# Two rounds of dense groups ahead of the edge steps, and the source relu ahead of the destination root, in a graph-network kernel

**Profiler page.** The page is one execution under the profiler, slowest core; times in us unless marked ns, Lnnn a source line. Parts: engine busy times, 40 slices in busy tenths (PEclk is TensorE's granted clock), DMA queues, the critical chain, the costliest instruction groups (busy, mean ns, idle before and its releaser), DMA issues. The chain is left out here.

```text
span 3424.1 us, 32062 instructions
## 1 busy us (share of the span) xinstructions
PE 1773.0 (52%) x7516; PEld 1253.8 (37%) x7615; DVE 1882.3 (55%) x6697; ACT 671.4 (20%) x1283; POOL 2420.1 (71%) x2387
## 2 busy tenths in 40 slices
PE   0594986751455356666444666644456665443000
PEld 0241433321333235554333555533345554332000
DVE  7763854442666465445666444466644446666331
ACT  0231333320111112222111222211112221111000
POOL 8777777777666326776776777677767776774776
PEclk9997997865666666777777667777767777775555
DMA  5786885321333535443432444343334332221110
GB/s 178 188 269 179 251 258 158 102 86 33 108 108 99 188 128 160 141 141 97 110 86 82 123 139 149 117 105 86 86 89 123 115 105 72 61 62 53 46 46 19
DMA packets 345177, 406.13 MB, mean 119 GB/s; under 512 B 120639, under 2 KB 188188, under 8 KB 344348
## 3 DMA queue, kind: packets, MB, share of 16 engines
q1 hardware_dynamic: 221200, 266.26, 25.3%
q10 hardware_dynamic: 48524, 88.23, 7.3%
q0 software_dynamic: 75264, 49.58, 7.1%
HBM read 266.41 MB, written 183.65 MB: 131 GB/s over the span
## 5 line engine op out<-in xcount | busy, mean ns | idle before, releaser
L1384 POOL DMA_INDIRECT wide<-dst_rows,lidx x744 | 759.3, 1021 | 350.4 <-issue 225.6
L1396 POOL DMA_INDIRECT gath<-msg_rows,addr_i x600 | 614.5, 1024 | 220.7 <-issue 195.1
L1636 PE MATMUL bank<-ident,vr 128*128 128x128 f32 (+1 forms) x392 | 98.3, 400 | 447.4 <-DVE vr L827 447.4
L1431 ACT ACTIVATE lns<-lns,const 128x8 f32<-128x8 f32 (+1 forms) x255 | 75.8, 297 | 1257.4 <-DVE lns L810 1257.4
L965 DVE SCALAR_TENSOR_TENSOR vr<-vr,keep,gath 128x64 f32<-128x64 f32 x597 | 171.5, 287 | 223.2 <-DMA gath<-msg_rows,addr_i 204.4
L1348 POOL DMA_INDIRECT slot_rows<-wide,addr_i x200 | 206.4, 1032 | 110.9 <-issue 55.6
L1411 POOL DMA_INDIRECT out_dram<-vr,last_i x200 | 207.1, 1036 | 98.3 <-issue 60.7
L949 DVE TENSOR_TENSOR ring_d<-bank,inv 128x256 f32<-128x256 f32 x186 | 78.3, 424 | 310.3 <-PE bank L1803 307.2
L1791 PE MATMUL bank<-ident,wide 128*128 128x128 f32 x372 | 86.3, 374 | 298.8 <-DMA wide<-dst_rows,lidx 286.6
L1340 POOL DMA_INDIRECT rec<-node_table,srci x200 | 194.8, 974 | 63.8 <-issue 63.8
L1636 PEld LDWEIGHTS bank<-ident,vr 128*128 128x128 f32 (+1 forms) x392 | 70.4, 208 | 461.1 <-DVE vr L827 455.7
(11 more groups left out here) (279 smaller groups left out, 4382.9 us busy)
## 6 DMA issues: line engine op xcount, KB each, us to landing
xr<-in_x_dram SPq DMA_DIRECT2D x101, 256.0 KB, 5.6
node_hid<-aT ACTq DMA_DIRECT2D x97, 256.0 KB
tile_w<-rel_all SPq DMA_DIRECT2D x248, 97.5 KB
rel_w<-tile_w SPq DMA_DIRECT2D x93, 260.0 KB
wide<-slot_rows SPq DMA_DIRECT2D x93, 256.0 KB
msg_rows<-ring_d SPq DMA_DIRECT2D x93, 256.0 KB, 4.3
xr<-node_hid SPq DMA_DIRECT2D x87, 256.0 KB
out_dram<-orow SPq DMA_DIRECT2D x87, 256.0 KB
```

The lines of the kernel that those rows point to most:

```text
L1384: pool.indirect_dma_start(out=wide_flat[b][:, k * D:(k + 1) * D], out_offset=None, in_=dst_rows[l][:, :], in_offset=bass.IndirectOffsetOnA ...
L1396: pool.indirect_dma_start(out=gath[b][:, k * D:(k + 1) * D], out_offset=None, in_=msg_rows[:, :], in_offset=bass.IndirectOffsetOnAxis(ap=a ...
L1636: ins = pe.transpose(dest[:, j * p:(j + 1) * p], rows[0:p, j * P:(j + 1) * P], ident[0:p, 0:p])
```

**Old kernel.**

| what | value |
|---|---|
| median of three runs | 3425.1 us |
| profiled execution, and its span | 3425.84 us, 3424.1 us |
| GpSimd busy | 2420.1 us, 71% |
| VectorE, TensorE (matmul), ScalarE busy | 55%, 52%, 20% |
| granted TensorE clock, mean of the span | 0.726 |
| chain that ended last | GpSimd 24%, issue 8%; next VectorE, DMA and TensorE, 1% each |
| scatters into slots (L1348), 200 of them | 1032 ns mean, 0.30 us issue ahead of most |
| gathers of the first four slots | end at 1226.9 us |
| load of `agg` (L1226), 6400 KB | issued 1259.5, 19.9 us to landing |
| GpSimd busy from 1301.4 to 1560.0 | 199.1 of 258.6 us, with 0.30 us of issue ahead of each gather of 1.0 |

**Task.**

```python
neigh = segment_sum(h[src], dst, N)
y = relu(((1 + eps) * h + neigh) @ W1 + b1) @ W2 + b2
y = relu((y - mean(y)) * rsqrt(var(y) + 1e-5) * gamma + beta)      # batch norm over all nodes
x1 = layernorm(x + (h + y))                                        # h is x
# three layers: per (node, relation) mean of the sources' rows, times the relation's matrix,
# plus the node's row times the root matrix; relu between the layers
h = relu(rgcn(x1, w0)); h = relu(rgcn(h, w1)); g = rgcn(h, w2)
out = layernorm(x1 + g)
```

**Change tried.** Of the 11 dense groups ahead of the layers, eight are taken out of the rounds behind the edge steps and made a stage of their own, `early`, in two rounds of four, on every engine between the batch statistics and the first edge step. Three groups are left behind the edge steps, in one round, and the two rounds behind `slots_ready` are gone. In an edge step ScalarE does the source relu before the root (Sqrt) of the destination's variance. SyncE loads for the next edge step but one before it stores the rows of the present one, and it issues the first edge loads once the early rounds' sums are read. The functions `dense_x1`, `dense_sum`, `dense_out`, `dense_y`, `turn_x1`, `root_0` to `root_2`, `copy_x1` and `root_relus` move up unchanged, except that `dense` takes the stage as an argument.

```diff
 MIXED = L * STEPS
-DENSE_ONLY = GD - MIXED
-FIRST = dict(dense=MIXED, mix=0)
+EARLY = 2 * U
+DENSE_ONLY = GD - MIXED - EARLY
+FIRST = dict(early=MIXED, dense=MIXED + EARLY, mix=0)
...
-        size = dict(edge=2 * GE, dense=DENSE_ONLY, mix=MIXED, fin=GE)
+        size = dict(early=EARLY, edge=2 * GE, dense=DENSE_ONLY, mix=MIXED, fin=GE)
...
 # VectorE
+            def dense(stage, i, us):
+                dense_x1(stage, i, us)
+                dense_out(stage, i, us)
+            rounds(dve, EARLY, U, lambda i, us: dense("early", i, us))
+
             dve.wait_ge(tab_out, 16 * 2)
             for g in range(GE):
                 edge(g)
...
-            dense(*dense_rounds[0])
+            dense("dense", *dense_rounds[0])
...
             for i, us in dense_rounds[1:]:
-                dense(i, us)
+                dense("dense", i, us)
...
 # SyncE
+            rounds(sp, EARLY, U, lambda i, us: load_nodes("early", i, us))
+            sp.wait_ge(S["v2_ready"], at("v2_ready", "early", U + EARLY))
             for g in range(2):
                 load_edge(g)
             for g in range(GE):
-                store_edge(g)
                 if g + 2 < GE:
                     load_edge(g + 2)
+                store_edge(g)
...
 # ScalarE
+            rounds(act, EARLY, U, lambda i, us: dense("early", i, us))
+
             for g in range(GE):
                 d, s = 2 * g, 2 * g + 1
                 u = s % U
                 act.wait_ge(src_turned, g + 1)
                 act.activation(xT[u][:, :], bank[2 * u][:, :], ACT.Copy).then_inc(src_copied, 1)
-                root_std("edge", "var_ready", "std_ready", d // U, [(d % U, P)], 0)
                 act.wait_ge(src_hid, g + 1)
                 act.activation(aT[u][:, :], bank[2 * u + 1][:, :], ACT.Relu, bias=b1c[:, 0:1],
                                scale=eps1[:, 0:1]).then_inc(src_relu, 1)
+                root_std("edge", "var_ready", "std_ready", d // U, [(d % U, P)], 0)
                 root_std("edge", "var_ready", "std_ready", s // U, [(u, P)], 0)
...
 # TensorE
+            rounds(pe, EARLY, U, lambda i, us: dense("early", i, us))
             for g in range(GE):
```

More of the change, by code:

```diff
@@ L329, in build @@
         per_group = {
-            "y_ready": ["edge", "dense"],
-            "v_ready": ["edge", "dense"],
+            "y_ready": ["edge", "dense", "early"],
+            "v_ready": ["edge", "dense", "early"],
             "v_final": ["fin"],
[L333 to L337, removed]
+            "v_stats": ["edge", "dense", "early", "fin"],
+            "x1_ready": ["edge", "dense", "early", "fin"],
+            "x1_turned": ["dense", "early"], "x1_copied": ["dense", "early"], "r0_ready": ["dense", "early"], "r0_relu": ["dense", "early"],
+            "r1_ready": ["dense", "early"], "r1_relu": ["dense", "early"], "r2_ready": ["dense", "early"],
+            "v2_ready": ["dense", "early"], "v2_stats": ["dense", "early"], "out_ready": ["dense", "early"],
         }
-        size = dict(edge=2 * GE, dense=DENSE_ONLY, mix=MIXED, fin=GE)
+        size = dict(early=EARLY, edge=2 * GE, dense=DENSE_ONLY, mix=MIXED, fin=GE)
         def in_turn(stages):
@@ L353, in build @@
         plan = {k: [(s, size[s]) for s in in_turn(v)] for k, v in per_group.items()}
-        ln_stages = in_turn(["edge", "dense", "fin"])
+        ln_stages = in_turn(["early", "edge", "dense", "fin"])
         plan["ln_step"] = [(s, 4 * norms(s)) for s in ln_stages]
@@ L358, in build @@
         for k, c in (("ln2_step", 4), ("var2_ready", 1), ("std2_ready", 1)):
-            plan[k] = [(s, c * norms(s)) for s in in_turn(["dense"])]
+            plan[k] = [(s, c * norms(s)) for s in in_turn(["early", "dense"])]
         for u in range(U):
-            plan[f"loaded{u}"] = [("edge", 16 * uses("edge", u) * (1 + is_dst(u))), ("dense", 32 * uses("dense", u)),
+            plan[f"loaded{u}"] = [("early", 32 * uses("early", u)), ("edge", 16 * uses("edge", u) * (1 + is_dst(u))), ("dense", 32 * uses("dense", u)),
                                   ("mix", 32 * uses("mix", u))]
-            plan[f"stored{u}"] = [("edge", 16 * uses("edge", u) * is_dst(u)), ("dense", 16 * uses("dense", u))]
+            plan[f"stored{u}"] = [("early", 16 * uses("early", u)), ("edge", 16 * uses("edge", u) * is_dst(u)), ("dense", 16 * uses("dense", u))]
             plan[f"x1_loaded{u}"] = [("fin", 16 * per_buffer(GE, U, u))]
@@ L855, in edge @@
                 dve.tensor_copy(wide[b][:, :, D:WD], rec[:, g * T:(g + 1) * T, :]).then_inc(wide_ready, 1)
[L856 to L861, removed]
             def dense_x1(stage, i, us):
@@ L868, in dense_sum @@
                 for u, p in us:
-                    sm = f"stored{u}" if stage == "dense" else f"out_stored{u}"
+                    sm = f"out_stored{u}" if stage == "mix" else f"stored{u}"
                     dve.wait_ge(S["r2_ready"], nth("r2_ready", stage, i, u))
@@ L878, in dense_out @@
                 layer_norm(stage, i, us, orow, st2, lns2, lnb2, LN2)
-            def dense(i, us):
-                dense_x1("dense", i, us)
-                dense_out("dense", i, us)
+            def dense(stage, i, us):
+                dense_x1(stage, i, us)
+                dense_out(stage, i, us)
+            rounds(dve, EARLY, U, lambda i, us: dense("early", i, us))
+            dve.wait_ge(tab_out, 16 * 2)
+            for g in range(GE):
+                edge(g)
+            for u in (0, 2):
+                dve.wait_ge(S[f"stored{u}"], at(f"stored{u}", "edge", 16 + 16 * uses("edge", u)))
+            dve.wait_ge(S["x1_ready"], at("x1_ready", "edge", 2 * GE))
             dense_rounds = []
             rounds(dve, DENSE_ONLY, U, lambda i, us: dense_rounds.append((i, us)), last=REST)
-            dense(*dense_rounds[0])
+            dense("dense", *dense_rounds[0])
             for h in range(4):
@@ L1094, in load_nodes @@
                     g = FIRST[stage] + i * width(stage) + u
-                    hid = aT[u] if stage == "dense" else hid_mix[u]
+                    hid = hid_mix[u] if stage == "mix" else aT[u]
                     sp.wait_ge(S["v_ready"], free("v_ready", stage, i, u))
-                    if stage == "dense" and i:
+                    if stage != "mix" and i:
                         sp.wait_ge(S["r1_ready"], at("r1_ready", stage, (i - 1) * U + u + 1))
@@ L1497, in root_relus, with dense @@
                     act.activation(xT[u][:, 0:4 * p], bank[2 * u + 1][:, 0:4 * p], ACT.Relu, bias=rootb[1][:, 0:1]).then_inc(S["r1_relu"], 1)
[L1499 to L1503, removed]
-                for u, p in us:
-                    act.wait_ge(S["out_ready"], nth("out_ready", "dense", i, u))
-                    act.dma_start(node_rows(out, FIRST["dense"] + i * U + u, p), orow[u][0:p, :]).then_inc(S[f"stored{u}"], 16)
-            rounds(act, DENSE_ONLY, U, dense, last=REST)
+            def dense(stage, i, us):
+                root_std(stage, "var_ready", "std_ready", i, us, 0)
+                copy_x1(stage, i, us)
+                root_relus(stage, i, us)
+                root_std(stage, "var2_ready", "std2_ready", i, us, 1)
+                for u, p in us:
+                    act.wait_ge(S["out_ready"], nth("out_ready", stage, i, u))
+                    act.dma_start(node_rows(out, FIRST[stage] + i * U + u, p), orow[u][0:p, :]).then_inc(S[f"stored{u}"], 16)
+            rounds(act, EARLY, U, lambda i, us: dense("early", i, us))
+            for g in range(GE):
+                d, s = 2 * g, 2 * g + 1
+                u = s % U
+                act.wait_ge(src_turned, g + 1)
+                act.activation(xT[u][:, :], bank[2 * u][:, :], ACT.Copy).then_inc(src_copied, 1)
+                act.wait_ge(src_hid, g + 1)
+                act.activation(aT[u][:, :], bank[2 * u + 1][:, :], ACT.Relu, bias=b1c[:, 0:1],
+                               scale=eps1[:, 0:1]).then_inc(src_relu, 1)
+                root_std("edge", "var_ready", "std_ready", d // U, [(d % U, P)], 0)
+                root_std("edge", "var_ready", "std_ready", s // U, [(u, P)], 0)
+            rounds(act, DENSE_ONLY, U, lambda i, us: dense("dense", i, us), last=REST)
             def copy_slots(l, j):
@@ L1700, in _ @@
             pe.wait_ge(s_dve, DV["w2n"])
[L1702 to L1715, removed]
             def dense_y(stage, i, us):
@@ L1720, in dense_y @@
                     pe.wait_ge(S["v2_ready"], free("v2_ready", stage, i, u))
-                    rows_out(bank[2 * u], aT[u] if stage == "dense" else hid_mix[u], w2n, bias3[0], p).then_inc(S["y_ready"], 1)
+                    rows_out(bank[2 * u], hid_mix[u] if stage == "mix" else aT[u], w2n, bias3[0], p).then_inc(S["y_ready"], 1)
             def turn_x1(stage, i, us):
@@ L1741, in root_2, with dense @@
                     rows_out(bank[2 * u], xT[u], root[2], bias3[3], p).then_inc(S["r2_ready"], 1)
[L1743 to L1748, removed]
+            def dense(stage, i, us):
+                dense_y(stage, i, us)
```

(21 more changed lines are left out.)

**After the run.** New time over old: 0.9689, so faster.

The changed kernel takes 3319.0 us (median) against 3425.0 us, the median of ten runs that include the first three: 106.0 us less, a ratio of 0.9689 with a 95% interval of 0.9679 to 0.9699. One of the eleven executions of the changed kernel was slow, with 4490.6 us at a granted clock of 1.0; it is left out of the ratio, why it was slow is not known, and the other ten took 3313.2 to 3327.7 us. The profiled execution took 3320.02 us, its span is 3318.2 us. The forecast was 3334 us, with a range of 3305 to 3368.

The account below looks back on a forecast made before the run. Three waits were taken to bound the kernel in turn: an edge step's chain, GpSimd's table look-ups, and dense rounds holding up the first slots. Terms 26 - 43 - 9 - 65 = -91 gave 3334 us, range 3305 to 3368.

Parts of the forecast that it names:

- The early rounds delay the edge steps by 26 us: Ahead of the edge steps: two rounds take about 85 us against VectorE's 58.9 us idle; first edge step ends 26 us later.
- Edge steps of 10.9 us in place of 12.7, minus 43 us: 24 edge steps: shrink from 12.7 us only to GpSimd's eight scatters, about 10.7 us; taken as 10.9, minus 43 us.
- the wait for the second product goes: In an edge step: with the relu first, VectorE's 3.41 us idle for the second product goes.
- The round of three in place of four, minus 9 us: Behind the edge steps: the round shrinks from four groups to three, 42.6 us against some 33, minus 9 us.
- The two late rounds gone: After 1211.14: both rounds vanish, GpSimd's 74.57 us wait for a weight load ends; less 10 us charged, minus 65 us.
- the charge: Ahead of the slot loads: the 6.4 MB load of agg now stands before them in the same queue, charged 10 us.
- Nothing given back behind that point: Behind the late rounds' place: GpSimd runs at its full rate, so the minus 65 us stays in the end time.
- The strongest way to slower: Whole kernel: early rounds 60 us each, edge steps gain nothing, TensorE costs 42 us again; +18, 3443 us; slower's chance 0.04.

**Why the prediction was right, and which term was mis-sized.**

The main cause of the outcome is that two waits on the path shrank. One is GpSimd's wait of 74.57 us for slot weights, behind two rounds of dense groups that held up VectorE and TensorE. It became 9.12 us, and moving the two rounds ahead of the edge steps was worth 54.1 us when done alone. The other is VectorE's wait of 3.4 us in every edge step for the second product, which came from a relu queued behind a root on ScalarE. Over the steps it fell from 81.8 to 21.2 us; with the new order alone it was 21.2 us too, and with the early rounds alone it stayed at 81.8. The new order was worth 60.9 us when done alone, more than half of the whole. Together they gave 106.0 us.

**The early rounds delay the edge steps by 26 us.** The direction and the mechanism were right, the size 21.4 us. The two rounds took 85.1 us (from the end of `w2n`, the weights scaled by the batch norm, at 746.1 to 831.17), as the forecast had them. With one of them left out, and its four groups out of the work, VectorE waited 21.0 us for the look-ups again and the kernel took 22.9 us less: one round hides whole, the other half. What came out smaller was beside the rounds: in this execution `w2n` was ready 2.6 us earlier than before, and the first edge step up to its table copy took 12.9 us, against 15.0 before, up to where the wait for the look-ups began.

**Edge steps of 10.9 us in place of 12.7, minus 43 us.** This is the term that was mis-sized: VectorE's steps took 10.16 us, minus 61.0 us. The forecast said they could shrink only to GpSimd's rate, eight scatters in 10.7 us, and took 10.9. That rate was right for GpSimd: its scatters ran from 845.25 to 1112.9, 10.7 us for eight. But it did not bind VectorE, since the rows go through a ring of four buffers, and a lead that grows by 0.55 us a step (10.71 less 10.16), 13 us in 24 steps, did not fill it: VectorE's only waits over these steps were for TensorE and ScalarE. It finished its last step at 1088, and GpSimd trailed by 25 us. The forecast also said that the wait for the second product goes; 21.2 of its 81.8 us stayed. The last scatters, with the start of each and its length:

```profile
1110.67 0.98 POOL L1353 DMA_INDIRECT slot_rows<-wide,addr_i  x1 [0.30 <-issue]
1111.95 0.98 POOL L1353 DMA_INDIRECT slot_rows<-wide,addr_i  x1 [0.30 <-issue]
```

**The round of three in place of four, minus 9 us.** This came out as minus 2.5. The round itself shrank as forecast: from the last table copy to the first read of the records it took 45.0 us before and 35.0 after. What the forecast left out is the read-back of the records behind it, which grew from 38.6 to 46.0 us. It can begin only when the last scatter has landed: SyncE issued the first of its loads 1.2 us behind the end of the last scatter, before and after. Before, the scatters ended at 1138.6 and the round at 1172.6, so three quarters of the records had arrived meanwhile. After, the scatters ended at 1112.9 and the round at 1123.0, and the quarters arrived one after another (timeline of VectorE before, then after):

```profile
1172.59 0.71 DVE L889 COPY slot_rec<-agg 128x186 f32<-128x186 f32 x3
1181.06 0.26 DVE L889 COPY slot_rec<-agg 128x186 f32<-128x186 f32 x1 [7.75 <-DMA agg<-slot_rows]
```

```profile
1123.02 0.25 DVE L892 COPY slot_rec<-agg 128x186 f32<-128x186 f32 x1
1127.23 0.26 DVE L892 COPY slot_rec<-agg 128x186 f32<-128x186 f32 x1 [3.96 <-DMA agg<-slot_rows]
1132.80 0.26 DVE L892 COPY slot_rec<-agg 128x186 f32<-128x186 f32 x1 [5.31 <-DMA agg<-slot_rows]
1138.40 0.26 DVE L892 COPY slot_rec<-agg 128x186 f32<-128x186 f32 x1 [5.34 <-DMA agg<-slot_rows]
```

SyncE asks for the fourth quarter only when VectorE has read the first, and that quarter came 8.5 us behind the round before and 15.4 after. With the early rounds alone and the old order of the relu, where VectorE is the slower of the two in the edge steps, the same stretch from the last table copy to `inv` shrank by 10.2 us. So what VectorE gained too much in the edge steps it waited for in part behind them: the two terms together were minus 63.5 us against a forecast of minus 52. Counted along GpSimd they read more simply: the scatters shorter by 47 us (314.8 to 267.7), and from the last scatter to `inv` 72.5 to 56.1 us.

**The two late rounds gone: 74.6 us of GpSimd's wait less 10 for the load of `agg`, minus 65.** Measured minus 65.8, with 9.12 us of a new wait. With the 6.4 MB load issued some slots later the wait was gone and the kernel took 9.3 us less, so the charge was right in kind and in size. The Trainium skill, on the page "DMA: Bandwidth & Descriptors", section "Queues, rings and completion order", says that SyncE owns one ring on each DMA engine and that its descriptors are consumed in ring order. The traces fit this: the slot's weights (260 KB), which SyncE began to issue at 1178.00, behind the large load, let GpSimd go only at 1193.5, while a store of 256 KB that ScalarE issued at 1185.20 landed in 5.2 us. So it was not only that the DMA engines were full; but a store is not a load, and no run issued the same load from another engine.

**Nothing given back behind that point.** GpSimd was busy 199.5 of the 258.6 us behind its fifth slot, against 199.1 before, and from there to the end the kernel took 2.1 us more. The strongest way to slower needed early rounds of 60 us, edge steps that gain nothing, and 42 us that TensorE would cost behind the fifth slot because no gathered slots were in hand. The rounds took 42.5 us on average, the edge steps gained 61 us, and nothing near 42 us shows behind the fifth slot. (Two rounds of 60 us are 35 us more than 85, where that sum has 34; nothing hangs on it.)

In sum: 21.4 - 61.0 - 2.5 - 65.8 + 2.1 = -105.8 against a forecast of 26 - 43 - 9 - 65 = -91. The edge steps gave 18 us more than forecast and the stretch behind them 6.5 us less, so two misses, linked as said above, offset each other in part. SyncE's changed order, to which the forecast gave no term, has none that shows: with the old order put back the kernel took 3318.0 us against 3319.0.

**What to carry to other kernels.**

Where one engine produces for another through a ring of buffers, price the two apart: as long as the ring does not fill, the consumer's rate bounds the consumer's last step and not the producer's, and the stage behind may wait for either. Whether it fills follows from the difference of the two rates and the number of steps; here 13 us of lead in 24 steps stayed within four buffers. Look for independent work that stands behind a serial stretch and put it where the same engines wait for something else; it hides up to the length of that wait and costs what is over, here half of the second of two rounds. When a stretch of work that hid a large transfer is taken away, move the transfer too, to where the engine that would wait behind it has work in hand.

**What the runs showed of the hardware.**

A 6.4 MB load at the head of the queue drove the DMA engines at a share of 0.97 and 346 GB/s in the 24.5 us behind `inv` (view of the stretches, after), against 123 GB/s in the same stretch with the load moved:

```profile
1169.00:1193.50 24.50, 14.14 (x67) 12.85 (x69) 8.22 (x27) 5.99 (x12) 11.96 (x12) 0.57 0.97 346
```

SyncE itself was held up too: two of the DMA-issuing instructions behind it took 4.43 and 5.39 us. With the large load moved, the same two took 0.33 and 0.44 us (timelines of SyncE, after and with the load moved).

```profile
1178.00 4.43 SPq L1197 DMA_DIRECT2D rel_w<-tile_w  x1
1182.47 5.39 SPq L1102 DMA_DIRECT2D xr<-node_hid  x1
1187.90 0.43 SPq L1103 DMA_DIRECT2D xr<-in_x_dram  x1
```

```profile
1177.71 0.33 SPq L1197 DMA_DIRECT2D rel_w<-tile_w  x1
1178.09 0.44 SPq L1102 DMA_DIRECT2D xr<-node_hid  x1
```

The size of the load ahead does not set this alone. Behind the same load at its later place, issued at 1321.2, the issuing instructions took 0.3 to 1.3 us. Behind the four loads of the records, 2108 KB each, one took 9.88 us (timeline of SyncE, after). What sets the length of the hold-up stays open.

```profile
1124.16 9.88 SPq L1197 DMA_DIRECT2D rel_w<-tile_w  x1
```
